# Batched graph attention in fp32: mirrored gram blocks by VectorE squares and a DRAM exchange in place of TensorE transposes

## The chip, the cores and the metric

One core of a Trainium2 chip (trn2). The metric is the device time of one execution in microseconds. The time before is the median of three runs, 1020.04 us (1019.98 to 1020.58).

## The reference

For 16 batches of x (512 x 512, float32), with one adjacency mask and four 512 x 512 weights:

```
z_l = x @ W_lang.T;  z_g = x @ W_grav.T;  v = x @ W_V.T
zn  = z_l / max(norm(z_l), EPS)
A_l = max(zn @ zn.T, 0) * not_eye
sq  = sum(z_g * z_g, -1)
d2  = max(sq + sq.T - 2 * (z_g @ z_g.T), 0)
A_g = exp(-d2 / (2 * sigma * sigma)) * not_eye
K_l, K_g = each of them times the mask, each row divided by its sum (at least 1e-8)
K   = w_l * K_l + (1 - w_l) * K_g
out = layernorm(x + (K @ v) @ W_O.T)
```

Two gram matrices are needed in each batch, z_g @ z_g.T (global) and z_l @ z_l.T (local). Both are symmetric.

## The kernel before, in words

**Precision.** Each fp32 operand of a product is held as a pair, a high part in fp32r (written by ScalarE, `split_hi`, L525) and the rest (written by VectorE, `split_lo`, L660). A product is three matmuls for each of four steps (`product_step`, L283 to L285): 12 matmuls of 512 columns for a row tile of 128 rows.

**Memory.** Four PSUM banks `g_bank` hold a gram matrix, a bank for 128 rows. The other four are a ring: each product of the stream (zg, zl, u, the transposed keys kT, out, and the two rows hsq and r) takes the next one, and TensorE claims it by waiting for `evacuated` (L270). In SBUF, x of a later batch lies in `xb` as blocks that VectorE turns in 32x32 squares into xT (L670); the block loads place the squares such that this is a full transpose (`load_blocks`, L221 to L225).

**Order.** Every engine has its order written out by hand in `batch`, and a loop whose body holds two batches (even and odd) runs over batches 0 to 13; `last_two` does batches 14 and 15. In batch b TensorE does: the global gram of b, zg0 of the next batch, the mirrors and the hsq row, zg1 to zg3, the local gram, zl0, the mirrors and the r row, zl1 to zl3, u0 to u2, kT0, u3, kT1, and the four outputs with kT2 and kT3 between them (L443 to L465). u is x times the product of the weights V and O.

**Mirrors.** Of the 16 blocks (128x128) of a gram matrix ten are computed: four diagonal ones and six others (`OFF_BLOCKS`, from `G_BLOCKS`). VectorE reads the diagonals for the squared norms (`diagonals`, L732). ScalarE copies the six other blocks into `off` (`copy_off`, L563, one instruction for a bank), and TensorE transposes each into its mirrored place in `g_bank` (`mirror`, L318 to L322). Then VectorE writes the exponents' arguments (`exponent`, L753), which needs full banks (`gg_full`) and the half squares as a row; ScalarE takes the exponential (L587). The local gram overwrites the banks, so its row tile i waits for exponent i (`exp_arg`, L399). The local banks are read by `mask_al` (L800) after `gl_full`, and its result is combined with the global part (L823) and transposed (kT).

**Queues.** All DMAs of the loop are issued by SP, in one order: after the last transpose of `xb`, the block load of x[b+2] (4 DMAs of 256 KB, in pieces of 128 bytes); the four stores of y of batch b, each after its rows are normalised (L859); the load of the residual x[b+1] into y (1 MB).

Of the kernel before, what the change touches and what calls it, by code (L numbers as in the profile page):

```python
# [36 lines left out]
F32 = mybir.dt.float32  # L37
# [65 lines left out]
def graph_attention(nc, x, adj, w_lang, w_grav, w_v, w_o, gate_logit, log_sigma, out):  # L103
# [16 lines left out]
    with ExitStack() as ctx:  # L120
# [84 lines left out]

        block = ctx.enter_context(nc.Block())
# [13 lines left out]
        def _(sp):  # L220
# [11 lines left out]
            def load_residual(b):  # L232

                sp.wait_ge(stored, b * (16 * T))
                sp.dma_start(y[:, :, :], x_rows[b]).then_inc(y_loaded, 16)
# [15 lines left out]
            def batch(b, parity, stream):  # L251

                sp.wait_ge(whole_transposed, b * T + 2 * T)
                load_blocks(xb, x_blocks[b + 2], xb_loaded)
                store_rows(b)
                load_residual(b + 1)
# [8 lines left out]
            all_batches(sp, batch, last_two)  # L265
# [3 lines left out]
        def _(pe):  # L269
# [112 lines left out]
            class Steps:  # L382
# [19 lines left out]
                def mirror_g(self, db):  # L402

                    pe.wait_ge(gg_off, (self.b + db) * T + T)
                    mirror(gg_full)
                    pe.wait_ge(hsq_widened, (self.b + db) + 1)
                    self.column_as_rows("hsq", db, hsq_wide)
# [35 lines left out]
            def batch(b, parity, stream):  # L443
                s = Steps(b, stream)

                s.gram_g(0)
                s.project("zg", 0)
                s.mirror_g(0)
                for i in range(1, T):
                    s.project("zg", i)  # L450
                s.gram_l(0)
                s.project("zl", 0)
                s.mirror_l(0)
                s.r_as_rows(0)
# [58 lines left out]
        def _(act):  # L513
# [39 lines left out]
            class Steps:  # L553
# [18 lines left out]

                def widen(self, db, ready, count, col, wide, done):

                    act.wait_ge(ready, count)
                    nc.scalar.activation(wide[:, :, :], col[:, :].unsqueeze(1).to_broadcast([P, P // T, T]),
                                         ACT.Copy).then_inc(done, 1)
# [18 lines left out]
            def until_zl(s):  # L596

                s.copy_off(0, gg_diag, gg_off)
                s.widen_hsq(0)
                s.hi("zg", 1, 0, zg)  # L600
                s.exp(0, 0)
                s.hi("zg", 1, 1, zg)
# [5 lines left out]
                s.copy_off(0, gl_diag, gl_off)  # L608
                s.widen_r(0)
                s.hi("zl", 1, 0, zl)  # L610
                s.hi("zl", 1, 1, zl)
# [4 lines left out]
            def batch(b, parity, stream):  # L616
                s = Steps(b, stream)
                until_zl(s)
# [37 lines left out]
        def _(dve):  # L656
# [62 lines left out]
            class Steps:  # L719
# [12 lines left out]
                def diagonals(self, db, rows_done, factor, col, done, row_tiles=range(T)):  # L732

                    for i in row_tiles:
# [4 lines left out]
                            .then_inc(done, 1)  # L739

# [16 lines left out]
                def exponents_row(self, db):  # L757

                    self.repeat_row("hsq", db)
                    dve.wait_ge(gg_full, (self.b + db) + 1)  # L760
                    dve.wait_ge(evacuated, self.stream.upto(("hsq", db, 0)))
# [100 lines left out]
            def until_zl(s):  # L862

                s.diagonals(0, gg_rows, 0.5, hsq, gg_diag)
                s.lo("zg", 1, 0, zg)
                s.exponents_row(0)
                for i in range(T):
                    s.exponent(0, i)
                s.lo("zg", 1, 1, zg)
# [7 lines left out]
                s.diagonals(0, gl_rows, 1.0, nsq, gl_diag)  # L877
# [12 lines left out]
            def batch(b, parity, stream):  # L890
                s = Steps(b, stream)
                u_next = u[1 - parity]
                until_zl(s)
# [171 lines left out]
```

## Time and profile before

| | |
|---|---|
| median of 3 runs | 1020.04 us |
| span of the profiled execution | 1016.6 us |
| its own time beside the span | not listed apart; the median is 3.4 us above the span |
| TensorE busy | 1002.1 us (99%), clock granted in full |
| VectorE busy | 646.2 us (64%) |
| ScalarE busy | 322.4 us (32%) |
| GpSimd busy | 151.8 us (15%) |
| DMA | 55.04 MB, mean 54 GB/s |
| one batch, from start to start | about 61.3 us |

A busy share says how long an engine had an instruction in it. Matmuls overlap, and their ends are modelled: two matmuls 0.23 us apart are each shown with 0.39 us, so on TensorE distances between starts count, not durations. Wait rows name who ended a wait. A time to landing runs from a DMA's issue on the queue to its semaphore.

### The profile page before, as it was taken

How to read it: one execution, taken by the hardware profiler on the slowest of the kernel's cores; microseconds unless marked ns; L12 is line 12 of the kernel's file. 1: busy time of each engine (PE TensorE's matmuls, PEld its weight loads, DVE VectorE, ACT ScalarE, POOL GpSimd, SP SyncE). 2: the span in 40 equal slices, each digit the busy share in tenths (PEclk: the TensorE clock that was granted, in tenths of full speed). 3: DMA queues.
4: the chain of work that ended last, by engine and by line, in shares of the span. 5: the costliest groups of instructions: out<-in, count | busy, mean ns of one | idle time of the engine just before them, and what ended most of it. 6: DMA issues, size and time to landing. Idle time of an engine off the chain costs nothing.

```text
span 1016.6 us, 15123 instructions
## 1 busy us (share of the span) xinstructions
PE 1002.1 (99%) x5194; PEld 867.0 (85%) x5194; DVE 646.2 (64%) x1786; ACT 322.4 (32%) x632; POOL 151.8 (15%) x155
## 2 busy tenths in 40 slices
PE   9999999999999999999999999999999999999997
PEld 7788888888888888888888889888898888888885
DVE  4565757657485674757757586574856748477488
ACT  4333233232422333233232332324233232242341
POOL 1202111021200212102021100212001121010231
PEclk9999999999999999999999999999999999999999
DMA  8320130403104040140401304031040401403001
GB/s 218 72 43 1 46 80 5 121 0 94 31 21 104 0 117 7 42 84 0 124 0 59 66 11 113 0 97 28 21 103 0 114 11 42 83 0 125 1 21 63
DMA packets 155378, 55.04 MB, mean 54 GB/s; under 512 B 133824, under 2 KB 137920, under 8 KB 155328
## 3 DMA queue, kind: packets, MB, share of 16 engines
q1 hardware_dynamic: 153216, 53.49, 20.9%
q10 hardware_dynamic: 2112, 1.05, 0.4%
q14 instruction: 39, 0.32, 0.1%
q8 instruction: 11, 0.18, 0.1%
HBM read 37.75 MB, written 16.78 MB: 54 GB/s over the span
## 4 chain that ended last, share of the span: by engine, by line
issue 66%; PE 20%; POOL 11%; DVE 2%; POOLq 0%; DMA 0%; ACT 0%; DVEq 0%
POOL mask_r L1014 6%; PE ring L283 5%; PE ring L285 5%; PE ring L284 4%; POOL rstd L1021 3%; PE g_bank L283 2%; PE g_bank L285 2%; PE g_bank L284 2%; POOL r L1008 1%; PE g_bank L278 1%; PE ring L278 1%; POOL u_odd_lo L996 1%; PE g_bank L321 0%; DMA y<-in_x_dram 0%; DVE al L823 0%
## 5 line engine op out<-in xcount | busy, mean ns | idle before, releaser
L660 DVE TENSOR_TENSOR zl_lo<-ring,zl_hi 128x512 fp32r<-128x512 f32 x64 | 44.1, 691 | 117.3 <-ACT zl_hi L525 117.3
L569 ACT ACTIVATE off<-g_bank 128x128 f32<-128x128 f32 (+1 forms) x128 | 40.4, 331 | 227.8 <-DVE diag_out L736 227.3
L1021 POOL TENSOR_TENSOR rstd<-var_eps,neg_half 128x1 f32<-128x1 f32 x64 | 46.0, 719 | 410.2 <-DVE var_eps L855 410.2
L283 PE MATMUL ring<-xT_hi,wgT_hi 128*128 128x512 f32 x256 | 101.6, 397 | 0.0
L283 PE MATMUL ring<-xT_hi,wlT_hi 128*128 128x512 f32 x256 | 101.4, 396 | 0.0
L283 PE MATMUL ring<-wvo_hi,xT_hi 128*128 128x512 f32 x256 | 101.0, 395 | 0.0
L285 PE MATMUL ring<-xT_hi,wlT_lo 128*128 128x512 f32 x256 | 99.9, 390 | 0.0
L285 PE MATMUL ring<-wvo_hi,xT_lo 128*128 128x512 f32 x256 | 99.8, 390 | 0.0
L285 PE MATMUL ring<-xT_hi,wgT_lo 128*128 128x512 f32 x256 | 99.8, 390 | 0.0
L284 PE MATMUL ring<-xT_lo,wgT_hi 128*128 128x512 f32 x256 | 99.8, 390 | 0.0
L284 PE MATMUL ring<-xT_lo,wlT_hi 128*128 128x512 f32 x256 | 99.8, 390 | 0.0
L284 PE MATMUL ring<-wvo_lo,xT_hi 128*128 128x512 f32 x256 | 99.6, 389 | 0.0
L736 DVE SCALAR_TENSOR_TENSOR diag_out<-g_bank,ident 128x128 bf16<-128x128 f32 x128 | 35.2, 289 | 91.8 <-PE g_bank L285 89.0
L1014 POOL TENSOR_TENSOR mask_r<-mask,row 128x512 f32<-128x512 f32 x63 | 79.9, 1300 | 53.4 <-DVE row L748 53.4
L660 DVE TENSOR_TENSOR zg_lo<-ring,zg_hi 128x512 fp32r<-128x512 f32 x64 | 43.8, 688 | 56.8 <-ACT zg_hi L525 56.6
L283 PE MATMUL g_bank<-zg_hi 128*128 128x384 f32 (+1 forms) x256 | 79.2, 309 | 0.0
L285 PE MATMUL g_bank<-zl_hi,zl_lo 128*128 128x384 f32 (+1 forms) x256 | 79.1, 309 | 0.0
L285 PE MATMUL g_bank<-zg_hi,zg_lo 128*128 128x384 f32 (+1 forms) x256 | 79.1, 309 | 0.0
L283 PE MATMUL g_bank<-zl_hi 128*128 128x384 f32 (+1 forms) x256 | 79.0, 309 | 0.0
L284 PE MATMUL g_bank<-zg_lo,zg_hi 128*128 128x384 f32 (+1 forms) x256 | 79.0, 309 | 0.0
L284 PE MATMUL g_bank<-zl_lo,zl_hi 128*128 128x384 f32 (+1 forms) x256 | 79.0, 309 | 0.0
L1008 POOL TENSOR_TENSOR r<-nsq_max,neg_half 128x4 f32<-128x4 f32 x16 | 16.9, 1057 | 375.4 <-DVE nsq_max L781 375.4
(121 smaller groups left out, 2248.8 us busy)
## 6 DMA issues: line engine op xcount, KB each, us to landing
xb<-in_x_dram SPq DMA_DIRECT2D x60, 256.0 KB, 4.7
out_dram<-y SPq DMA_DIRECT2D x60, 256.0 KB, 2.0
y<-in_x_dram SPq DMA_DIRECT2D x14, 1024.0 KB, 5.7
y<-in_x_dram SPq DMA_DIRECT2D x4, 256.0 KB, 5.3
al<-in_L_gnn_W_grav_dram ACTq DMA_DIRECT2D x4, 256.0 KB, 5.9
ag<-in_L_gnn_W_lang_dram SPq DMA_DIRECT2D x1, 1024.0 KB, 9.8
xb<-in_L_gnn_W_V_dram SPq DMA_DIRECT2D x1, 1024.0 KB, 11.9
mask_r<-in_L_gnn_W_O_dram SPq DMA_DIRECT2D x4, 256.0 KB, 9.1
```

What stands on the lines that cost most here:

```text
L278: last = nc.tensor.transpose(bank[:, j * P:(j + 1) * P], blk, ident[:, :])
L283: nc.tensor.matmul(psum, lh, rh, start=k == 0, stop=False)
L284: nc.tensor.matmul(psum, lh, rl, start=False, stop=False)
L285: return nc.tensor.matmul(psum, ll, rh, start=False, stop=k == T - 1)
L569: nc.scalar.activation(off[:, mine[0]:mine[-1] + 1, :], g_bank[i][:, j0 * P:(j0 + len(mine)) * P] .rearrange("p (c n) -> p c n", n=P), ACT ...
L660: nc.vector.tensor_tensor(pair[1][:, i, :], bank[:, :], pair[0][:, i, :].bitcast(F32), ALU.subtract).then_inc(evacuated, 1)
L736: nc.vector.scalar_tensor_tensor(out=diag_out[:, i, :], in0=g_bank[i][:, i * P:(i + 1) * P], scalar=factor, in1=ident[:, :], op0=ALU.mult, ...
L996: nc.gpsimd.tensor_tensor(wv[1][:, k, :], wv_nat[:, k, :], wv[0][:, k, :].bitcast(F32), ALU.subtract).then_inc(wv_split, 1)
L1008: nc.gpsimd.tensor_tensor(r[:, :], nsq_max[:, :], neg_half[:, :], ALU.pow).then_inc(r_ready, 1)
L1014: nc.gpsimd.tensor_tensor(mask_r[:, i, :], mask[:, i, :], row[:, :], ALU.mult)\
L1021: nc.gpsimd.tensor_tensor(rstd[:, i:i + 1], var_eps[:, i:i + 1], neg_half[:, 0:1], ALU.pow)\
```

## The change

In the 14 batches of the loop the mirrors are made without TensorE. After each diagonal VectorE turns the bank's computed blocks beside it in 32x32 squares, from PSUM into `off` (L794 of the changed kernel). When all four banks' blocks of a gram are there, SP stores `off` (384 KB) to a DRAM tensor, waits for that store, and loads it back in four DMAs of 96 KB, one for each quarter of the partitions, which puts the squares into their mirrored places. When these have landed, ScalarE copies the blocks into the banks with four instructions (`copy_mirrors`), where it formerly had four copies out of them. Around that the orders are changed: ScalarE has the copies of the global mirrors after the high part of zg0 and those of the local ones after the high part of zl0; VectorE has the low part of zg1 ahead of the exponents; SP has a loop of its own over single batches, in which the block load of x stands ahead of the y stores, then come the trip of the global blocks, the residual load and the trip of the local blocks. `last_two` keeps TensorE's mirrors.

```diff
@@ SP
+            def turn_off(which, b, rows_done):
+                g = ("g", "l").index(which)
+                sp.wait_ge(rows_done, b * T + T)
+                sp.dma_start(off_turned[g], off_wide).then_inc(off_stored, 16)
+                sp.wait_ge(off_stored, b * 32 + (g + 1) * 16)
+                for d in range(QN):
+                    sp.dma_start(off_wide[d * Q:(d + 1) * Q, :].rearrange("j (b r) -> j b r", b=QN),
+                                 off_by_part[g, d]).then_inc(off_loaded, 16)
+            def load_x(b):
+                sp.wait_ge(whole_transposed, b * T)
+                load_blocks(xb, x_blocks[b], xb_loaded)
+            def turns(b, residual=True):
+                turn_off("g", b, gg_off)
+                if residual:
+                    load_residual(b)
+                turn_off("l", b, gl_off)
-            def batch(b, parity, stream):
-                sp.wait_ge(whole_transposed, b * T + 2 * T)
-                load_blocks(xb, x_blocks[b + 2], xb_loaded)
-                store_rows(b)
-                load_residual(b + 1)
+            def batch(b):
+                load_x(b + 3)
+                store_rows(b)
+                turns(b + 1)
...
-            all_batches(sp, batch, last_two)
+            load_x(2)
+            turns(0, residual=False)
+            with sp.Fori(0, B - 3) as step:
+                batch(step)
+            store_rows(B - 3)
+            load_residual(B - 2)
+            last_two(B - 2, None)
@@ TensorE, batch
                 s.project("zg", 0)
-                s.mirror_g(0)
+                s.hsq_as_rows(0)
...
                 s.project("zl", 0)
-                s.mirror_l(0)
                 s.r_as_rows(0)
@@ ScalarE
+                def copy_mirrors(self, which, done):
+                    act.wait_ge(off_loaded, self.b * (32 * QN) + (16 * QN) * (("g", "l").index(which) + 1))
+                    mirrored = off_wide.rearrange("p (b s i) -> p s b i", b=QN, i=Q)
+                    for j in (1, 2, 3, 0):
+                        mine = [s for s, (_, c) in enumerate(OFF_BLOCKS) if c == j]
+                        i0 = OFF_BLOCKS[mine[0]][0]
+                        last = nc.scalar.activation(
+                            g_bank[j][:, i0 * P:(i0 + len(mine)) * P].rearrange("p (s b i) -> p s b i", b=QN, i=Q),
+                            mirrored[:, mine[0]:mine[-1] + 1, :, :], ACT.Copy)
+                    last.then_inc(done, 1)
...
-                s.copy_off(0, gg_diag, gg_off)
+                if not by_dma:
+                    s.copy_off(0, gg_diag, gg_off)
                 s.widen_hsq(0)
                 s.hi("zg", 1, 0, zg)
+                if by_dma:
+                    s.copy_mirrors("g", gg_full)
+                s.hi("zg", 1, 1, zg)
                 s.exp(0, 0)
-                s.hi("zg", 1, 1, zg)
...
                 s.hi("zl", 1, 0, zl)
+                if by_dma:
+                    s.copy_mirrors("l", gl_full)
                 s.hi("zl", 1, 1, zl)
@@ VectorE
-                def diagonals(self, db, rows_done, factor, col, done, row_tiles=range(T)):
+                def diagonals(self, db, rows_done, factor, col, done, row_tiles=range(T), turned=None):
...
+                        if turned is not None:
+                            mine = [s for s, (a, _) in enumerate(OFF_BLOCKS) if a == i]
+                            j0 = OFF_BLOCKS[mine[0]][1]
+                            nc.vector.transpose(
+                                off_wide.rearrange("p (d s i) -> p s d i", d=QN, i=Q)[:, mine[0]:mine[-1] + 1],
+                                g_bank[i][:, j0 * P:(j0 + len(mine)) * P]).then_inc(turned, 1)
...
                 s.lo("zg", 1, 0, zg)
-                s.exponents_row(0)
+                s.repeat_row("hsq", 0)
+                s.lo("zg", 1, 1, zg)
+                s.exponents_full(0)
                 for i in range(T):
                     s.exponent(0, i)
-                s.lo("zg", 1, 1, zg)
```

TensorE's order in the loop, from the end of zg0 on (`off` in L321 are the six mirrors, `hsq_wide` the row of half squares). Before:

```order
L285 MATMUL ring<-xT_hi,wgT_lo 128x512
L404 REGISTER_ALU
L321 MATMUL g_bank<-ident,off 128x128 x6
L406 REGISTER_ALU
L273 REGISTER_ALU
L420 MATMUL ring<-ident,hsq_wide 128x128
```

and of the change:

```order
L316 MATMUL ring<-xT_hi,wgT_lo 128x512
L440 REGISTER_ALU
L304 REGISTER_ALU
L454 MATMUL ring<-ident,hsq_wide 128x128
L304 REGISTER_ALU
L314 MATMUL ring<-xT_hi,wgT_hi 128x512
```

The six mirrors have gone; the row of half squares follows zg0 directly.

VectorE's order at the loop's head in the changed kernel (the four diagonals of the global gram with the transposes, then the low part of zg0, the row, the low part of zg1):

```order
L794 STREAM_TRANSPOSE off<-g_bank 128x4x32
L710 ISA
L711 TENSOR_TENSOR zg_lo<-ring,zg_hi 128x512
L802 ISA
L803 MEMSET wait_carrier 128x2
L805 STREAM_SHUFFLE row<-ring 128x128 x4
L710 REGISTER_ALU
L711 TENSOR_TENSOR zg_lo<-ring,zg_hi 128x512
L821 REGISTER_ALU
L810 SCALAR_TENSOR_TENSOR ag<-g_bank,hsq,row 128x512 x4
```

The second low part (L711) stood behind the four exponents (L810) and now stands ahead of them.

SP's order in the changed loop, from the last of the four block loads to the jump back:

```order
L230 DMA xb<-in_x_dram 32x64x32
L235 ISA
L236 ISA
L236 DMA out_dram<-y 128x512
...
L261 DMA off_turned<-off 128x768
L262 ISA
L264 DMA off<-off_turned 32x4x192 x4
L240 REGISTER_ALU
L241 ISA
L241 DMA y<-in_x_dram 128x4x512
L261 DMA off_turned<-off 128x768
```

Two trips (L261, L264) stand in the order, with the residual load (L241) between them, all behind the block load and the y stores.

## Rows read from the trace of the kernel before

**Rows 1.** The page, parts 1 and 2: busy time; TensorE's granted clock by slice.

```profile
PE 1002.1 (99%) x5194; PEld 867.0 (85%) x5194; DVE 646.2 (64%) x1786; ACT 322.4 (32%) x632; POOL 151.8 (15%) x155
...
PEclk9999999999999999999999999999999999999999
```

**Rows 2.** Timeline of TensorE, batch 7: start us, us, engine, line, operation.

```profile
494.60 0.40 PE L283 MATMUL ring<-xT_hi,wgT_hi 128*128 128x512 f32 x1
...
497.35 0.82 PE L321 MATMUL g_bank<-ident,off 128*128 128x128 f32 x6
498.00 0.27 PE L420 MATMUL ring<-ident,hsq_wide 128*128 128x128 f32 x1
...
506.30 0.33 PE L283 MATMUL g_bank<-zl_hi 128*128 128x384 f32 x1
```

**Rows 3.** TensorE's waits: waiter, releaser, us in total, times, longest us.

```profile
PE g_bank L321 <- ACT off L569: 3.4, 5, 0.9
```

**Rows 4.** Timeline of VectorE, end of batch 6 and head of batch 7.

```profile
484.67 0.70 DVE L670 STREAM_TRANSPOSE whole<-xb 128x512 f32<-128x512 f32 x1
...
494.80 0.29 DVE L736 SCALAR_TENSOR_TENSOR diag_out<-g_bank,ident 128x128 bf16<-128x128 f32 x1 [1.14 <-PE g_bank L285]
```

**Rows 5.** Timeline of VectorE at the loop's jump back, head of batch 12.

```profile
799.57 0.55 DVE L859 TENSOR_SCALAR y<-y,mv,rstd 128x512 f32<-128x512 f32 x1 [0.44 <-POOL rstd L1021]
803.19 0.29 DVE L736 SCALAR_TENSOR_TENSOR diag_out<-g_bank,ident 128x128 bf16<-128x128 f32 x1 [3.08 <-PE g_bank L285]
...
805.43 0.08 DVE L736 DVE_READ_ACCUMULATOR diag_out<-g_bank,ident 128x1 f32 x1 [1.53 <-issue]
805.53 0.29 DVE L736 SCALAR_TENSOR_TENSOR diag_out<-g_bank,ident 128x128 bf16<-128x128 f32 x1
```

**Rows 6.** Timeline of TensorE, same place.

```profile
802.68 0.40 PE L283 MATMUL ring<-xT_hi,wgT_hi 128*128 128x512 f32 x1
...
806.20 0.88 PE L321 MATMUL g_bank<-ident,off 128*128 128x128 f32 x6 [0.61 <-ACT off L569]
```

**Rows 7.** Groups by line and form: count, busy us, mean ns, idle before.

```profile
L660 DVE TENSOR_TENSOR zg_lo<-ring,zg_hi 128x512 fp32r<-128x512 f32 x64 | 43.8, 688 | 56.8 <-ACT zg_hi L525 56.6
...
L670 DVE STREAM_TRANSPOSE whole<-xb 128x512 f32<-128x512 f32 x60 | 42.0, 701 | 0.1
...
L525 ACT ACTIVATE zg_hi<-ring 128x512 fp32r<-128x512 f32 x64 | 38.1, 595 | 52.2 <-PE ring L285 51.9
...
L569 ACT ACTIVATE off<-g_bank 128x256 f32<-128x256 f32 x64 | 22.9, 383 | 167.3 <-DVE diag_out L736 167.3
...
L576 ACT ACTIVATE hsq_wide<-hsq 128x128 f32<-128x128 f32 x16 | 4.8, 301 | 0.0
```

**Rows 8.** The page, part 6: DMA issues, KB each, median us to landing.

```profile
xb<-in_x_dram SPq DMA_DIRECT2D x60, 256.0 KB, 4.7
out_dram<-y SPq DMA_DIRECT2D x60, 256.0 KB, 2.0
```

**Rows 9.** Timeline of TensorE, batch 0: its first projection after the gram.

```profile
64.12 0.40 PE L283 MATMUL ring<-xT_hi,wgT_hi 128*128 128x512 f32 x1
```

**Rows 10.** Timeline of SP's queue, block load issued with nothing ahead of it.

```profile
61.44 4.99 SPq L224 DMA_DIRECT2D xb<-in_x_dram  x4
```

**Rows 11.** Tile xb in 61 to 67 us: landing times of those four transfers.

```profile
DMA to landing us min/median/max: 3.5/4.3/4.6
```

**Rows 12.** Windows of 1 us: engines' busy us, PEclk, DMA share, GB/s.

```profile
62.00:63.00 1.00, 1.00 (x11) 1.00 (x10) 1.00 (x6) 0.11 (x1) 0.00 (x0) 1.00 0.07 12
...
69.00:70.00 1.00, 1.00 (x6) 0.80 (x5) 0.89 (x3) 0.00 (x0) 0.00 (x0) 1.00 0.01 2
```

**Rows 13.** Window of 0.2 us inside one 256 KB store of y.

```profile
486.00:486.20 0.20, 0.20 (x3) 0.16 (x2) 0.20 (x1) 0.04 (x1) 0.00 (x0) 1.00 1.13 430
```

**Rows 14.** Timeline of VectorE, then of TensorE, before the first key transposes.

```profile
529.41 1.41 DVE L823 SCALAR_TENSOR_TENSOR al<-al,scale_l,ag 128x512 f32<-128x512 f32 x2
...
533.24 0.60 PE L278 MATMUL ring<-ident,al 128*128 128x128 f32 x4
```

More of the change, by code:

```diff
@@ L204, in graph_attention @@
             sem("bn_written"), sem("moments"), sem("var_ready"), sem("rstd_ready"), sem("y_done"))
+        off_stored = sem("off_stored")
+        off_loaded = sem("off_loaded")
+        off_turned = nc.dram_tensor("off_turned", [2, P, len(OFF_BLOCKS) * P], F32).ap()
+        off_by_part = off_turned.rearrange("g (b j) (d r) -> g d j b r", j=Q, d=QN)
+        off_wide = off[:, :, :].rearrange("p s n -> p (s n)")
         block = ctx.enter_context(nc.Block())
@@ L405, in mirror_g, with hsq_as_rows @@
                     mirror(gg_full)
+                    self.hsq_as_rows(db)
+                def hsq_as_rows(self, db):
                     pe.wait_ge(hsq_widened, (self.b + db) + 1)
@@ L594, in scale_ag, with until_zl @@
                             .then_inc(ag_scaled, 1)
-            def until_zl(s):
-                s.copy_off(0, gg_diag, gg_off)
+            def until_zl(s, by_dma=False):
+                if not by_dma:
+                    s.copy_off(0, gg_diag, gg_off)
                 s.widen_hsq(0)
                 s.hi("zg", 1, 0, zg)
+                if by_dma:
+                    s.copy_mirrors("g", gg_full)
+                s.hi("zg", 1, 1, zg)
                 s.exp(0, 0)
-                s.hi("zg", 1, 1, zg)
                 s.exp(0, 1)
@@ L607, in until_zl @@
                 s.hi("zg", 1, 3, zg)
-                s.copy_off(0, gl_diag, gl_off)
+                if not by_dma:
+                    s.copy_off(0, gl_diag, gl_off)
                 s.widen_r(0)
                 s.hi("zl", 1, 0, zl)
+                if by_dma:
+                    s.copy_mirrors("l", gl_full)
                 s.hi("zl", 1, 1, zl)
@@ L617, in batch @@
                 s = Steps(b, stream)
-                until_zl(s)
+                until_zl(s, by_dma=True)
                 for i in range(3):
@@ L759, in exponents_row, with exponents_full @@
                     self.repeat_row("hsq", db)
+                    self.exponents_full(db)
+                def exponents_full(self, db):
                     dve.wait_ge(gg_full, (self.b + db) + 1)
@@ L860, in normalise, with until_zl @@
                                             ALU.subtract, ALU.mult).then_inc(y_done, 1)
-            def until_zl(s):
-                s.diagonals(0, gg_rows, 0.5, hsq, gg_diag)
+            def until_zl(s, by_dma=False):
+                s.diagonals(0, gg_rows, 0.5, hsq, gg_diag, turned=gg_off if by_dma else None)
                 s.lo("zg", 1, 0, zg)
-                s.exponents_row(0)
+                s.repeat_row("hsq", 0)
+                s.lo("zg", 1, 1, zg)
+                s.exponents_full(0)
                 for i in range(T):
                     s.exponent(0, i)
-                s.lo("zg", 1, 1, zg)
                 s.mask_ag(0, 0)
@@ L876, in until_zl @@
                 s.scale_of_ag(0)
-                s.diagonals(0, gl_rows, 1.0, nsq, gl_diag)
+                s.diagonals(0, gl_rows, 1.0, nsq, gl_diag, turned=gl_off if by_dma else None)
                 s.clamp_norms(0)
@@ L892, in batch @@
                 u_next = u[1 - parity]
-                until_zl(s)
+                until_zl(s, by_dma=True)
                 s.lo("u", 1, 0, u_next)
```

## The prediction

> **What bounds the kernel now.** I read the page first [rows 1]. TensorE is busy for 1002.1 of the 1016.6 us of the span, with its full clock granted in all 40 slices; VectorE (64%) and ScalarE (32%) have room. The page's chain of waits ended last names mostly GpSimd and "issue", but those rows stand beside TensorE's work; what decides is the timeline of TensorE, where matmul follows matmul. So two things move the time: work taken off TensorE, and idle time put on it.
>
> In batch 7 [rows 2] the first projection (zg0) starts at 494.60, the six mirrors at 497.35, the row of half squares at 498.00, and the local gram at 506.30. The timeline overstates each matmul, since they overlap (0.82 us for six); what counts is from start to start: 0.65 us for six mirrors. TensorE's waits [rows 3] say that mirrors also waited five times for ScalarE's copies, 3.4 us in all. Where, VectorE's timeline tells. Every second batch is the head of a loop that holds two. At the head of batch 12 VectorE stands still for 3.08 us and then, inside the diagonals, for 1.53 us for which no wait accounts [rows 5], so that its last diagonal ends at 805.8, 3.1 us after zg0 began at 802.68; TensorE idles 0.61 us [rows 6]. In batch 7 the last diagonal ends at 495.1, 0.5 us after zg0 began [rows 4]. The two kinds of batch need separate sums.
>
> **What goes.** The 14 batches of the loop lose 12 mirrors each: 14 x 2 x 0.65 = **18.2 us** off TensorE. Their waits go too, **3.4 us** [rows 3]. The profiled execution has a span of 1016.6 us; the median of 1020.0 is 3.4 us more and includes what lies around the span. I subtract from the median: 1020.0 - 18.2 - 3.4 = 998.4 us, if nothing new waits.
>
> **What comes: the trip of the blocks.** All times below are from the start of zg0. TensorE asks for the first exponent (it frees a bank for the local gram) after 506.30 - 494.60 = 11.70 us, less the mirrors' 0.65: **11.05 us**. Ahead of that stands a chain, each link waiting for the one before.
>
> - VectorE: after each diagonal a transpose. 512 columns take 0.70 us [rows 7], so 256 take about 0.35 and 128 about 0.2. In odd batches only the last one is late: 0.5 + 0.2 = 0.7 us. In even batches the second stop comes after some five instructions, and the new transposes push diagonals behind it: the last diagonal ends at about 3.6 and the last transpose at 3.9 us (3.3 if none is pushed).
> - Store of 384 KB to DRAM: no row has it. Lower bound, 2.0 us for 256 KB [rows 8]; upper, 1.5 times that, 3.0. At the 430 GB/s seen inside a store [rows 13], the extra 128 KB are 0.3: I take 2.4.
> - Four loads of 96 KB, after SP has seen the store land (0.1): at least the 2.0 of a store, at most the 4.6 us of the slowest of four block loads [rows 11]. I take 3.4, next to the 3.5 of the first, which also started on an empty queue. The **trip** is 2.4 + 0.1 + 3.4 = **5.9 us** (4.1 to 7.7).
> - ScalarE: four copies, two at 0.38 and two at about 0.3 = 1.3 us; the rounding of zg1, which now stands behind them, 0.6; VectorE's low part of zg1, which stands ahead of the exponents, 0.7; the first exponent, also 512 columns wide, 0.7 [rows 7]. Together 3.3 us.
>
> Odd batches: 0.7 + 5.9 + 3.3 = 9.9 us, 1.15 before TensorE asks. **Nothing is lost**; the cover is zg0 to zg3, and without it the whole trip would be bare.
>
> Even batches: 3.9 + 5.9 + 3.3 = 13.1 us, **2.0 us late**. Part of that shows earlier: ScalarE widens the half squares after the last diagonal (3.6 + 0.3 = 3.9), but TensorE wants them at 497.35 - 494.60 = 2.75, so it idles 1.2 us there. That is inside the 2.0, not added; it is the floor however fast the trip is (0.7 if no diagonal is pushed). Six such batches (2 to 12): **12.0 us**.
>
> Batch 0: its block load of x is issued at 61.44 and holds SP until 66.43 [rows 10]; packets flow from 62.9 to 69.0 [rows 12]. The new store queues behind them and lands at about 70.5; 3.5 for the loads and 3.3 for the rest give 77.3. TensorE asks at 64.12 + 11.05 = 75.2 [rows 9]. **2.1 us**, once.
>
> **The moved queue.** SP now issues the block load at the tail of each batch, once the last transpose of xb has ended (485.3 [rows 4]), ahead of the y stores. By batch 0 it holds SP for 5.0 us, to 490.3, and its packets run 1.5 to 7.6 us after issue, to 492.9. The four stores follow, each with less than a microsecond of packets, to about 495.7. The last row of y is ready some 2.6 us before zg0 [rows 5], so the stores are out by then. The turned blocks are asked for at 495.3 or later: no backlog. The residual load now leaves behind the first four loads, some 5 us later, with tens of microseconds to spare. The copies before the mirrors (one set of four, 0.38 or less each) leave ScalarE; as many come back.
>
> The local gram makes the same trip under zl0 to zl3 and u0 to u2. The first combined block is written at about 530.1, TensorE transposes it at 533.24 [rows 14]: 3.1 us spare. The missing mirrors take 1.3 of it, and the copies hold ScalarE, by the same links, some 0.9 longer than now. 0.9 is left: nothing lost up to a trip of about 6.8 us.
>
> **Sum:** 998.4 + 12.0 + 2.1 = 1012.5; I say **1012 us**.
>
> **A rule that speaks against the sum, and one that carries it.** TensorE's six mirrors cost 0.65 us [rows 2] against a trip estimated at 5.9 us. The Trainium skill, VectorE: DVE Perf Modes, section "Rules for kernel authors", says to transpose 128x128 blocks on TensorE where the result may go to PSUM, as here. By that rule there is no gain and the time stays at 1020; it is a rival below. Of the stops at the head of even batches [rows 5], Runtime: NRT & Kernel Launch of the Trainium skill, section "Instruction fetch mechanics", says that a taken branch to code outside the small window held on the engine must fetch it first. That agrees with stops in every second batch only, and it means that the changed kernel keeps them; without them my sum would be 998.4 + 2.1 = 1000.5.
>
> **The rivals.**
> - *Short trip, floor only.* The trip is 5.0 us or less. Six floors of 0.7 to 1.2 and at most 1.2 in batch 0: 1003 to 1007 us. For: stores land in 2.0. Against: two transfers in a row and a queue with other traffic.
> - *Even batches do not wait at all,* as code lies differently: about 1000.5 us. Against: the prologue's code is unchanged on VectorE, so the loop's head lies where it did.
> - *All given back:* trip of about 7.0 us. Even batches 3.1 x 6 = 18.6, batch 0 3.2: 1020 us. This is where the rule on transposes comes out true.
> - *Slower: the DRAM trip becomes the bound of every batch.* Place: SP's wait for the store, then ScalarE's wait for the four loads, with the rounding of zg1 and all exponents behind it. From a trip of 7.05 us the odd batches wait too, from 6.8 the local gram's, and each further microsecond costs 14 us. At 7.7 us, both upper bounds: 998.4 + 6 x 3.8 + 3.9 + 7 x 0.65 = 1030 us. For: loads into 32 partitions took up to 4.6 us [rows 11], and a store must be seen to land before its readers start. Against: those moved far more and smaller packets.
> - *The change doesn't do what it says:* excluded for the loop, whose order of TensorE lacks the mirrors; the last two batches keep theirs, and I count no gain there.
>
> **How the numbers follow.** The forecast (trip 5.1 to 6.6, even batches wait, 1007 to 1017) has 0.50; the short trip 0.22; no waits 0.05; given back 0.09; slower 0.14. 0.2% is about 2 us, what a measurement here can tell. Faster: 0.50 + 0.22 + 0.05 = 0.77; same 0.09; slower 0.14. Range: down to the short trip's 1003, up past "given back" to 1023, where the slower case starts.
>
> **What would show it.** In the changed profile: TensorE's busy time down by some 18 us with the clock at full; no mirrors before batch 14; in odd batches no idle time before the local gram; in even ones about 1.2 us before the half squares' row and under 1 us before the local gram, released by VectorE; issue of the store to landing of the last load 5.9 us; ScalarE waiting on the DMA, some 5 us each time. Wrong if odd batches wait too, if the store queues behind the block load in every batch, or if the key transposes wait.

## The result and the profile after

Over 20 runs of each kernel the changed one takes 1015.4 us in the median (1012.46 to 1019.92), the one before 1019.83 us (1018.38 to 1020.58). The ratio is 0.9961, 95% interval 0.9951 to 0.9971: faster by 0.4%. The prediction was 1012 us, range 1003 to 1023. The runs of the changed kernel spread over 7.5 us, those of before over 2.2; what lies behind that is told below.

The profiled execution has a span of 1014.1 us against 1016.6. From its page, parts 1, 5 and 6 (columns as before):

```profile
PE 989.9 (98%) x5026; PEld 852.1 (84%) x5026; DVE 667.9 (66%) x1898; ACT 315.7 (31%) x632; POOL 151.8 (15%) x155
...
L613 ACT ACTIVATE g_bank<-off 128x128 f32<-128x128 f32 (+1 forms) x112 | 30.6, 320 | 105.0 <-DMA off<-off_turned 105.0
...
xb<-in_x_dram SPq DMA_DIRECT2D x60, 256.0 KB, 4.3
out_dram<-y SPq DMA_DIRECT2D x60, 256.0 KB, 2.8
...
off_turned<-off SPq DMA_DIRECT2D x28, 384.0 KB, 2.3
off<-off_turned SPq DMA_DIRECT2D x112, 96.0 KB, 2.2
```

TensorE's busy time is down by 12 us, not by the 18 that were taken off it; that is the first sign that something else costs time on TensorE itself (5.1 us of it are the falls of the clock told below). The store lands after 2.3 us, each load after 2.2. The y stores now land after 2.8 us instead of 2.0 [rows 8]: they queue behind the block load (2.0 again in experiment 10, where the load stands behind them). TensorE's waits:

```profile
PE ring L454 <- ACT hsq_wide L621: 11.4, 6, 2.0
...
PE g_bank L314 <- DVE ag L810: 1.9, 3, 1.4
```

The wait before the row of half squares comes six times, 11.4 us in all; the wait for the first exponent shows in three places with 1.9 us. The first is where most of the loss lies. The timeline at the head of batch 12, VectorE, then ScalarE, then TensorE:

```profile
801.82 0.29 DVE L787 SCALAR_TENSOR_TENSOR diag_out<-g_bank,ident 128x128 bf16<-128x128 f32 x1 [3.12 <-PE g_bank L316]
...
805.01 0.29 DVE L787 SCALAR_TENSOR_TENSOR diag_out<-g_bank,ident 128x128 bf16<-128x128 f32 x1 [1.97 <-issue]
...
805.46 0.25 DVE L787 SCALAR_TENSOR_TENSOR diag_out<-g_bank,ident 128x128 bf16<-128x128 f32 x1
...
805.65 0.31 DVE L794 STREAM_TRANSPOSE off<-g_bank 128x128 f32<-128x128 f32 x1
805.76 0.31 ACT L621 ACTIVATE hsq_wide<-hsq 128x128 f32<-128x128 f32 x1 [13.08 <-DVE diag_out L787]
806.20 0.32 PE L454 MATMUL ring<-ident,hsq_wide 128*128 128x128 f32 x1 [2.05 <-ACT hsq_wide L621]
```

This answers to [rows 5, 6]. VectorE again comes 3.12 us late out of the jump, and then stops again, now for 1.97 us; this second stop ends 3.19 us after the first diagonal began, against 2.24 before. The last diagonal is over at 805.7, ScalarE widens it at 805.76, and TensorE, which was ready before 804.2, gets its row at 806.20. The trip of batch 8, on SP, ScalarE and TensorE in turn:

```profile
559.96 0.33 SPq L261 DMA_DIRECT2D off_turned<-off  x1
562.32 1.75 SPq L264 DMA_DIRECT2D off<-off_turned  x4
...
565.84 1.09 ACT L613 ACTIVATE g_bank<-off 128x128 f32<-128x128 f32 x4 [5.32 <-DMA off<-off_turned]
...
568.87 1.38 ACT L632 ACTIVATE ag<-ag,scal 128x512 f32<-128x512 f32 x2 [1.42 <-DVE ag L810]
568.89 0.44 PE L314 MATMUL g_bank<-zl_hi 128*128 128x384 f32 x1
```

Store issued 559.96, loads from 562.32, copies into the banks from 565.84: a trip of 5.9 us. The local gram starts at 568.89, half a microsecond after the last projection's last matmul has started: 0.3 us late, against 2.07 us before the row.

The third part of the loss needs the granted clock. Windows of 1 us in batch 6 (the column before the last two is the clock):

```profile
435.00:436.00 1.00, 0.00 (x0) 0.00 (x0) 0.59 (x4) 0.00 (x0) 0.00 (x0) 1.00 0.00 0
436.00:437.00 1.00, 0.40 (x2) 0.41 (x3) 0.37 (x4) 0.79 (x2) 0.00 (x0) 1.00 0.02 8
437.00:438.00 1.00, 1.00 (x4) 0.77 (x4) 1.00 (x6) 0.00 (x0) 0.00 (x0) 0.54 0.80 319
438.00:439.00 1.00, 1.00 (x4) 0.81 (x3) 0.55 (x5) 0.00 (x0) 0.00 (x0) 0.50 0.19 74
...
440.00:441.00 1.00, 1.00 (x5) 0.82 (x4) 0.00 (x0) 0.00 (x0) 0.00 (x0) 0.76 0.74 207
441.00:442.00 1.00, 1.00 (x6) 0.82 (x5) 0.00 (x0) 0.00 (x0) 0.00 (x0) 1.00 0.56 164
```

TensorE idles until 436.60, and from about 437.1 to 440.5 only half of its clock is granted (1.2 instead of 2.4 GHz). The profile has three such falls in the loop (from 314.2, 437.1 and 682.8), each 3.4 us long and filled with matmuls, so each costs 1.7 us of TensorE's time; they stand behind idle times of 1.93, 1.96 and 1.87 us. Idle times of 1.69, 1.92 and 2.05 us in batches 2, 8 and 12 have none behind them. In the kernel before, no idle time in the loop is above 0.9 us and no fall occurs there.

The account, from one row of half squares to that of the next batch, over the 14 distances of the loop: 861.8 us before, 860.1 after. A distance without any wait is 61.21 us before and 59.90 after; the last one keeps its global mirrors. So the mirrors took 17.7 us off the distances (and 0.65 off batch 0 ahead of them), the old waits went with 4.9 us, and new idle time came with 15.8 us: 14.1 in the six even batches, 1.7 in batch 0. The falls of the clock add 5.1. They are not wholly extra: in the three batches with a fall nothing waits before the local gram any more, since TensorE asks later. An even batch with a fall lost 3.8 us, one without 2.6, so a fall made it 1.1 us longer.

### The profile page after: what moved, and what is told of

It reads as the page before. It is cut to its first block, busy times and chain, and to the rows that moved or that the text cites. A ratio compares the mean times of both kernels' runs of the same rounds, so it can differ in the third digit from the quotient of the medians.

```text
span 1014.1 us, 15108 instructions
## 1 busy us (share of the span) xinstructions
PE 989.9 (98%) x5026; PEld 852.1 (84%) x5026; DVE 667.9 (66%) x1898; ACT 315.7 (31%) x632; POOL 151.8 (15%) x155
## 4 chain that ended last, share of the span: by engine, by line
issue 66%; PE 19%; POOL 11%; DVE 2%; DMA 1%; POOLq 0%; ACT 0%; SPq 0%; DVEq 0%; ACTq 0%
POOL mask_r L1076 6%; PE ring L314 4%; PE ring L316 4%; PE ring L315 4%; POOL rstd L1083 3%; PE g_bank L314 2%; PE g_bank L316 2%; PE g_bank L315 2%; POOL r L1070 1%; PE ring L309 1%; POOL u_odd_lo L1058 1%; PE g_bank L309 1%; DMA y<-in_x_dram 0%; DVE al L884 0%; DVE al L861 0%
## 5 line engine op out<-in xcount | busy, mean ns | idle before, releaser
L711 DVE TENSOR_TENSOR zl_lo<-ring,zl_hi 128x512 fp32r<-128x512 f32 x64 | 44.1, 690 | 125.0 <-ACT zl_hi L558 125.0
L711 DVE TENSOR_TENSOR zg_lo<-ring,zg_hi 128x512 fp32r<-128x512 f32 x64 | 43.7, 687 | 92.2 <-ACT zg_hi L558 92.2
L315 PE MATMUL ring<-xT_lo,wgT_hi 128*128 128x512 f32 x256 | 102.0, 398 | 0.0
L316 PE MATMUL ring<-xT_hi,wgT_lo 128*128 128x512 f32 x256 | 101.9, 398 | 0.0
L613 ACT ACTIVATE g_bank<-off 128x128 f32<-128x128 f32 (+1 forms) x112 | 30.6, 320 | 105.0 <-DMA off<-off_turned 105.0
```

Of the source, the lines that this page charges most:

```text
L315: nc.tensor.matmul(psum, lh, rl, start=False, stop=False)
L316: return nc.tensor.matmul(psum, ll, rh, start=False, stop=k == T - 1)
L613: last = nc.scalar.activation(g_bank[j][:, i0 * P:(i0 + len(mine)) * P].rearrange("p (s b i) -> p s b i", b=QN, i=Q), mirrored[:, mine[0]: ...
L711: nc.vector.tensor_tensor(pair[1][:, i, :], bank[:, :], pair[0][:, i, :].bitcast(F32), ALU.subtract).then_inc(evacuated, 1)
```

## The experiments

**1 and 2. VectorE's loop written out,** in the changed kernel and in the one before. The same edit in both:

```diff
-            all_batches(dve, batch, last_two)
+            for b in range(B - 2):
+                batch(b, b % 2, Stream(BATCH, b * len(BATCH) + n_pro, b * len(splits(BATCH)) + n_pro,
+                                       b % 2 * len(BATCH) % RING))
+            last_two(B - 2, Stream(LAST, (B - 2) * len(BATCH) + n_pro, (B - 2) * len(splits(BATCH)) + n_pro, 0))
```

> The changed kernel with VectorE's loop over batches written out, so that VectorE has no jump back; nothing else differs. Theory A (VectorE's stops at the loop head set the loss): in even batches TensorE now idles 2.07 us before the row of half squares and some 0.4 us before the local gram; with the stops gone both vanish, as do the falls of the granted clock that follow such idle time (three in the profile, 1.7 us each). Left is batch 0's 1.6 us: 1019.8 - 18.2 - 5.0 + 1.6 = about 998 us, and runs that agree within 1 us. Rival B (the DRAM trip sets the loss): the trip is as long as before, so under 3 us are won, 1012 to 1015 us.

> The kernel before with VectorE's loop written out. Both theories: the waits before the mirrors in even batches go, which the distances of batches in its trace put at 5.0 us in all: about 1014.8 us. It is the baseline for the run without stops: theory A wants 17 to 18 us less mirror time between the two, minus batch 0's 1.6.

Measured: 997.46 us (996.97 to 998.38), ratio to before 0.9783 (0.9770 to 0.9795), and 1014.64 us, ratio 0.9948 (0.9935 to 0.9961). Both as theory A has it. In the first trace every distance from batch 1 on is 59.9 us (the last, with its global mirrors, 60.5), in the second every one 61.2; between the medians lie 17.2 us, between the spans of the two profiles 16.3. The clock falls in neither loop. Batch 7 of the first, SP, ScalarE, VectorE, TensorE:

```profile
487.78 0.33 SPq L261 DMA_DIRECT2D off_turned<-off  x1
490.49 1.75 SPq L264 DMA_DIRECT2D off<-off_turned  x4
...
494.02 1.09 ACT L613 ACTIVATE g_bank<-off 128x128 f32<-128x128 f32 x4 [3.45 <-DMA off<-off_turned]
...
496.26 2.72 DVE L810 SCALAR_TENSOR_TENSOR ag<-g_bank,hsq,row 128x512 f32<-128x512 f32 x4
...
498.07 0.33 PE L314 MATMUL g_bank<-zl_hi 128*128 128x384 f32 x1
```

The trip takes 6.2 us (487.78 to 494.02), the first exponent is written at about 496.9, and TensorE starts the local gram at 498.07, without a wait: 1.1 us of cover, where the prediction had 1.15.

**3. No trip.** Left out is the exchange: ScalarE copies the squares as VectorE turned them, so the mirrored blocks hold wrong values.

```diff
-                sp.wait_ge(rows_done, b * T + T)
-                sp.dma_start(off_turned[g], off_wide).then_inc(off_stored, 16)
...
-                    act.wait_ge(off_loaded, self.b * (32 * QN) + (16 * QN) * (("g", "l").index(which) + 1))
+                    act.wait_ge(gg_off if which == "g" else gl_off, self.b * T + T)
```

> The changed kernel without the exchange through DRAM: SP issues neither the stores nor the loads of the blocks, and ScalarE copies the turned blocks into the banks as soon as VectorE has turned them, so the squares lie in the wrong places. Theory A: the row of half squares comes as late as before in even batches, so 2.07 us x 6 stay, and the falls of the clock with them; only 0.4 x 6 + 1.6 = 4 us go: about 1011 us. Rival B: with the trip everything goes, about 1000 us.

Measured: 1012.02 us (1011.04 to 1018.05), ratio 0.9941 (0.9921 to 0.9961). Without any trip TensorE's wait is the same as with it:

```profile
PE ring L448 <- ACT hsq_wide L615: 11.6, 6, 2.4
```

Without the trip the time is 3.4 us lower; batch 0 and the waits before the local gram are mended, and the profile has one fall of the clock in the loop where the change's has three. So the trip is not what costs most of the time; rival B, under which everything goes, falls.

**4. The row of half squares later.**

```diff
-BATCH = ([("zg", 1, 0), ("hsq", 0, 0), ("zg", 1, 1),
+BATCH = ([("zg", 1, 0), ("zg", 1, 1), ("hsq", 0, 0),
...
                 s.project("zg", 0)
+                s.project("zg", 1)
                 s.hsq_as_rows(0)
-                for i in range(1, T):
+                for i in range(2, T):
...
                 s.lo("zg", 1, 0, zg)
+                s.lo("zg", 1, 1, zg)
                 s.repeat_row("hsq", 0)
-                s.lo("zg", 1, 1, zg)
```

> The changed kernel with the row of half squares one projection later on TensorE (after zg1, in the stream's order too) and VectorE's low part of zg1 ahead of the row. Theory A with the prediction's sum (the row's wait is inside the lateness of the exponents, not added to it): the 2.07 us before the row vanish in even batches and come back as one wait of about 2.5 us before the local gram: 1014 to 1017 us, no gain. Rival C (the row's wait is a loss of its own): 6 x 2.07 = 12 us less, about 1003 us.

Measured: 1038.55 us (1035.38 to 1040.23), ratio 1.0183 (1.0168 to 1.0198): far above both. The wait moved as theory A says, into one piece before the local gram, but by TensorE's rows it is 3.0 to 3.9 us long. One reason is seen in the order: VectorE's four row copies (4 x 0.21 us), which had been done while it waited for ScalarE, now stand between the low part of zg1 and the exponents; that side of the edit I had not priced. And six of the seven pieces come with a fall of the clock, five of these 6.8 us long. Batch 8, timeline of TensorE, then windows of 1 us:

```profile
577.15 0.39 PE L316 MATMUL ring<-xT_hi,wgT_lo 128*128 128x512 f32 x1
581.16 0.69 PE L314 MATMUL g_bank<-zl_hi 128*128 128x384 f32 x1 [3.62 <-DVE ag L812]
```

```profile
579.00:580.00 1.00, 0.00 (x0) 0.00 (x0) 1.00 (x10) 0.00 (x0) 0.00 (x0) 1.00 1.04 406
580.00:581.00 1.00, 0.00 (x0) 0.00 (x0) 0.89 (x3) 0.00 (x0) 0.00 (x0) 0.53 0.15 57
581.00:582.00 1.00, 0.84 (x3) 0.84 (x4) 1.00 (x3) 0.86 (x2) 0.00 (x0) 0.50 0.00 0
...
585.00:586.00 1.00, 1.00 (x5) 1.00 (x4) 1.00 (x3) 0.00 (x0) 0.00 (x0) 0.50 0.00 0
586.00:587.00 1.00, 1.00 (x5) 1.00 (x4) 0.93 (x5) 0.00 (x0) 0.00 (x0) 0.55 0.00 0
587.00:588.00 1.00, 1.00 (x7) 1.00 (x7) 0.92 (x5) 0.00 (x0) 0.00 (x0) 1.00 0.00 0
```

The fall runs from 580.07 to 586.90; its first 1.1 us lie in the idle time, and the 5.7 us of matmuls in it cost 2.9. So the piece costs 3.6 us and the fall another 2.9, together the 6.5 us by which this distance exceeds 59.9. Longer idle time was followed by more: the idle times of about 2 us in the change by a fall of 3.4 us in three of six cases, those of 3.3 to 3.9 us here by one of 3.4 or 6.8 us in all six; the piece of 3.0 us in batch 0 had none. The run misses both expectations and so does not decide between them.

**5. A longer trip,** on the written-out kernel:

```diff
-                sp.dma_start(off_turned[g], off_wide).then_inc(off_stored, 16)
-                sp.wait_ge(off_stored, b * 32 + (g + 1) * 16)
+                for n in range(2):
+                    sp.dma_start(off_turned[g], off_wide).then_inc(off_stored, 16)
+                    sp.wait_ge(off_stored, b * 64 + g * 32 + (n + 1) * 16)
```

> The kernel with VectorE's loop written out, with each trip made longer by a second store of the same 384 KB and a wait for it (2.4 us). Measured without it: the trip is 6.2 us, the first exponent ready 1.1 us before TensorE asks, the first combined block 1.8 us before. Theory A (the trip is covered, by about that much): 1.3 us of new idle time before the local gram and some 0.6 before the key transposes in each of 13 batches, 2.4 in batch 0: 997.5 + 25 = about 1020 us, plus falls of the clock if such idle time brings them. Rival D (the trip is far from deciding, cover of several us): under 1000 us.

Measured: 1030.37 us (1029.57 to 1031.00), ratio 1.0106 (1.0091 to 1.0122). The waits appear in every batch at the two places named:

```profile
PE g_bank L315 <- DVE ag L811: 16.4, 14, 3.6
PE ring L310 <- DVE al L885: 8.3, 14, 0.7
```

About 1.1 us before the local gram and 0.7 before the key transposes in the settled batches, more in the first two; the distances there are 61.9 to 62.2 us, 2.0 to 2.3 above 59.9 where 1.9 was expected. The total is 10 us above the expected 1020, though. That figure was added up too low (13 batches at 1.9 and 2.4 for batch 0 are 27 us, which makes 1024.6); the rest is batch 0, with 4.0 us and one fall of the clock, batch 1, with 2.9, and the excess of the others. The trip has little slack: a store and its wait more, and the change is slower than the kernel before.

**6. Batch 0.**

```diff
-            load_x(2)
-            turns(0, residual=False)
+            turn_off("g", 0, gg_off)
+            load_x(2)
+            turn_off("l", 0, gl_off)
```

> The kernel with VectorE's loop written out, with SP's block load of x[2] behind the first trip in place of ahead of it. If the idle 1.96 us before the first local gram is the store queued behind that load, as the prediction has it, it goes: 995.5 us. If it is something else about the first batch, 997.5 us.

Measured: 996.36 us (995.04 to 996.74), ratio 0.9766 (0.9753 to 0.9779). The medians differ by 1.1 us and the intervals overlap, but the traces are plain: the wait before the first local gram (1.8 us in the row of waits, 1.96 from start to start) is gone, and the first distance falls from 61.99 to 60.13 us.

**7. Diagonals first** (with the loop):

```diff
                             .then_inc(done, 1)
-                        if turned is not None:
+                    if turned is not None:
+                        for i in row_tiles:
                             mine = [s for s, (a, _) in enumerate(OFF_BLOCKS) if a == i]
```

> The changed kernel (with its loop) with the four diagonals ahead of the four transposes. In even batches the last diagonal is then no longer pushed behind VectorE's second stop by transposes: the idle time before the row of half squares falls from about 2.0 to about 0.8 us, but the last transpose comes some 0.5 us later, and so the first exponent. Theory A (the later one of the two counts, idle times are not added): 0.5 us more in even batches, 1015 to 1019 us. Rival C (the row's wait is a loss of its own): 7 us less, about 1008 us.

Measured: 1023.76 us (1023.32 to 1024.30), ratio 1.0039 (1.0025 to 1.0052). TensorE's waits:

```profile
PE ring L454 <- ACT hsq_wide L621: 8.6, 6, 1.9
PE g_bank L314 <- DVE ag L811: 7.4, 7, 1.5
PE ring L454 <- ACT r_wide L621: 4.1, 14, 0.3
```

The wait before the half squares falls to 8.6 us only: with no transposes ahead of it VectorE's second stop begins earlier and lasts 2.3 to 2.5 us, but ends as late as in the change, 3.0 to 3.3 us after the first diagonal. A wait of 7.4 us appears before the local gram. A third one, before the row r, was not expected: the clamp of the local norms now stands behind four transposes, and 0.45 us in each of 14 batches make 6.3 us. The time is 5 us above theory A's range and 16 above rival C's. The run speaks against rival C, but too much moved for it to weigh alone.

**8. The local exchange alone.** TensorE's global mirrors and their copies are put back, and SP makes one trip a batch.

```diff
-                turn_off("g", b, gg_off)
...
-                s.hsq_as_rows(0)
+                s.mirror_g(0)
...
-                s.diagonals(0, gg_rows, 0.5, hsq, gg_diag, turned=gg_off if by_dma else None)
+                s.diagonals(0, gg_rows, 0.5, hsq, gg_diag)
```

> The changed kernel with the exchange for the local gram alone; the global mirrors are again ScalarE copies and TensorE transposes. Theory A (only the global gram stands at VectorE's stops): the 14 sets of local mirrors go without a new wait, 9.1 us, the waits of the kernel before stay, and the clock doesn't fall: 1010 to 1011 us, so less than the whole change. Rival B (each trip costs): 1015 us or more.

Measured: 1014.27 us (1013.36 to 1015.09), ratio 0.9948 (0.9934 to 0.9961): 3 to 4 us above theory A. The wait before the global mirrors, which this kernel shares with the one before, is not 3.4 us but

```profile
PE g_bank L351 <- ACT off L601: 7.8, 6, 1.8
```

though nothing of the exchange touches it. What is new ahead of that place is SP's order. That gave a further theory, E.

**9 and 10. The block load of x, moved.** In the kernel before, put at each batch's tail as the change has it; in the changed kernel, put back behind the first trip and the residual load:

```diff
@@ before
-            def batch(b, parity, stream):
-
-                sp.wait_ge(whole_transposed, b * T + 2 * T)
-                load_blocks(xb, x_blocks[b + 2], xb_loaded)
...
+            def batch(b):
+                load_x(b + 3)
                 store_rows(b)
                 load_residual(b + 1)
@@ changed
             def batch(b):
-                load_x(b + 3)
                 store_rows(b)
                 turns(b + 1)
@@ changed, turns
                     load_residual(b)
+                if load:
+                    load_x(b + 2)
                 turn_off("l", b, gl_off)
...
-            load_x(2)
             turns(0, residual=False)
```

> The kernel before, with nothing of the exchange, but with SP's block load of x at each batch's tail, ahead of the y stores, in a loop over single batches, as the change has it. In the kernel before VectorE's second stop ends 2.24 us after its first diagonal, in the changed kernel and in the runs without a trip or with the local exchange alone some 3.0 to 3.2 us after. Theory E (the moved block load delays the end of the second stop): here too about 3.0, and the wait of TensorE before the mirrors grows from 0.6 to about 1.4 us in even batches: 1019.8 + 6 x 0.8 = 1024 to 1025 us. Rival F (the changed code of VectorE delays it): 2.24 us and 1020 us.

> The changed kernel with its loops, with SP's block load of x back behind the y stores, the first trip and the residual load. Theory E: the second stop ends some 0.9 us earlier in even batches, the idle time before the row of half squares falls from 2.0 to about 1.15 us (the prediction's 1.2), the lateness of the first exponent from 2.5 to about 1.6, batch 0's 1.6 go, and with shorter idle times the clock falls less: 1015.4 - 6 x 0.9 - 1.6 = 1008 us with as many falls, 1004 with none. Rival F: only batch 0's 1.6 go, 1014 us.

Measured: 1023.93 us (1022.51 to 1026.46), ratio 1.0042 (1.0027 to 1.0057), and 1007.14 us (1005.51 to 1007.37), ratio 0.9869 (0.9852 to 0.9885). Theory E holds on both sides, as rival F wants 1020 and 1014. The ninth run, TensorE's waits, then at the head of batch 12 the timeline of VectorE:

```profile
PE g_bank L328 <- ACT off L576: 8.4, 6, 2.0
...
807.41 0.29 DVE L743 SCALAR_TENSOR_TENSOR diag_out<-g_bank,ident 128x128 bf16<-128x128 f32 x1 [3.58 <-PE g_bank L292]
...
807.84 0.29 DVE L743 SCALAR_TENSOR_TENSOR diag_out<-g_bank,ident 128x128 bf16<-128x128 f32 x1
810.52 0.08 DVE L743 DVE_READ_ACCUMULATOR diag_out<-g_bank,ident 128x1 f32 x1 [2.40 <-issue]
```

From the first diagonal to the end of the second stop 3.11 us, against 2.24 in [rows 5], and TensorE's wait before the mirrors is 2.0 us there, the longest of six. Over the six even batches the stop ends 3.0 to 3.1 us after the first diagonal in five and 2.45 us after it in batch 8, where TensorE's wait is the shortest, 0.9 us. In the tenth run the second stop lasts 1.1 to 1.3 us and ends 2.3 to 2.5 us after the first diagonal, as in the kernel before, and TensorE's waits are

```profile
PE ring L454 <- ACT hsq_wide L621: 5.8, 6, 1.1
...
PE g_bank L314 <- DVE ag L810: 0.8, 3, 0.4
```

half of those of the change, with no fall of the clock in the loop. The time is 3 us above the 1004 that was expected for a loop without falls. By the distances of the two profiles the tenth run has 5.6 us less before the rows, 1.5 less in batch 0, and only 3.2 less for the three falls and the waits before the local gram, which come back where no fall hides them.

What the moved load does to VectorE can be followed in the packets of the DMA trace, which holds a queue of the kind "instruction". Pages of the kernel before, of the change and of experiments 1 and 2 in turn, part 3 (packets, MB, share):

```profile
q14 instruction: 39, 0.32, 0.1%
...
q14 instruction: 39, 0.32, 0.1%
...
q14 instruction: 20, 0.16, 0.1%
...
q14 instruction: 19, 0.16, 0.0%
```

Half of the packets go when VectorE's loop alone is written out. Among those that go are two at the head of every even batch, so they are taken here as VectorE's fetches of code. In batch 12 of the kernel before they start at 801.27 and 803.69, in the change at 799.91 and 803.14; each takes 0.3 to 0.4 us. The first diagonal follows the first packet by 1.9 us in both kernels. The second packet comes 2.42 us after the first before, 3.23 us after it in the change, and that is the delay of the second stop. Ahead of it, SP's queue in the change, then windows of 1 us of the change and, last, one of the kernel before:

```profile
792.21 5.17 SPq L230 DMA_DIRECT2D xb<-in_x_dram  x4
797.64 2.96 SPq L236 DMA_DIRECT2D out_dram<-y  x4
...
801.00:802.00 1.00, 1.00 (x8) 0.87 (x7) 0.18 (x1) 0.00 (x0) 0.00 (x0) 1.00 1.05 404
802.00:803.00 1.00, 1.00 (x6) 0.83 (x5) 1.00 (x6) 0.00 (x0) 0.00 (x0) 1.00 0.47 180
...
802.00:803.00 1.00, 1.00 (x10) 0.96 (x9) 0.00 (x0) 0.00 (x0) 0.00 (x0) 1.00 0.03 10
```

The block load's own packets (128 bytes) have ended by 800.0, 0.1 us after the first fetch began. What fills the DMA engines between the two fetches are the y stores (packets of 2 KB) that had queued behind the load. In all six even batches of the change the second fetch starts within 0.01 us of the end of the last store packet, 3.15 to 3.35 us after the first. In the kernel before and in the tenth run the stores have ended by 1.3 us after the first fetch (2.2 in batch 2 of the kernel before), and the second comes after 2.4 to 2.7 us. In batch 8 of the ninth run they end 2.58 us after it, and the second fetch comes after 2.59. So the fetch stood behind the stores that the load had pushed onto the jump. This rests on the times of the packets; no run moved the stores without the load.

**11. Both remedies.** The written-out loop of experiment 1 with the late block load of experiment 10.

> Both remedies: the changed kernel with VectorE's loop written out and the block load late. Without a jump there is no stop for the load to lengthen, so it equals the run with the loop written out and batch 0 mended: 996.4 us within 1 us. If the late block load brings a wait of its own (the local trip queues behind it), it is slower.

Measured: 995.82 us (994.99 to 996.60), ratio 0.9761 (0.9748 to 0.9775). This is the lowest median, 2.4% under the kernel before, where the change as it stood had 0.4%; from experiment 6 (996.36 us) it is not told apart, as the two intervals overlap.

## Why the prediction came out as it did, step by step

*The mirrors' work.* Held: 1.31 us in each distance, as 2 x 0.65.

*The old waits.* Too small. I took the 3.4 us of the row that names TensorE as waiter; the distances between batches, and experiment 2, give 4.9 to 5.2. The matmuls' modelled ends hide part of a wait in that row.

*The trip and its cover in odd batches.* Held: 5.9 and 6.2 us against 5.9, cover 1.1 against 1.15; experiment 5 shows that this cover is all there is. The local gram's trip costs nothing, as forecast.

*The even batches.* The mechanism held, VectorE's stops at the loop's head (experiments 1 to 3), but the step "it is the floor however fast the trip is", with 1.2 us, failed: the wait before the row is 2.0 us, and is most of the 2.35 us that each even batch lost where 2.0 were forecast. The term that was mis-sized is the end of VectorE's diagonals: 3.6 us after zg0 began in the prediction, 4.5 us measured in batch 12. The fault lies in "The moved queue": I asked there whether the block load delays a data transfer, and took it that "the stores are out by then". They are not: their packets run until 803.1, when zg0 has been going for 1.9 us, and VectorE's second fetch of code starts only then. The first stop is as long as before (3.12 us against 3.08); the second ends 3.1 to 3.2 us after the first diagonal instead of 2.2 to 2.5. Alone the moved load made the kernel before 4 us slower (experiment 9); put back, it made the change 8 us faster, of which some 1.5 are batch 0's (experiment 10). With it put back, the last diagonal ends 3.3 to 3.6 us after zg0 began and the wait before the row is 1.0 to 1.3 us from start to start: the 3.6 and the 1.2 of the prediction. The Trainium skill says in Runtime: NRT & Kernel Launch, section "Instruction fetch mechanics", that the sequencer "drives its own DMA queue" to fetch code. The trace agrees: 39 packets of the kind "instruction" on queue 14, and 20 once VectorE's loop is written out.

The two places that the prediction names, "before the half squares' row" and "before the local gram", are thus the right ones; the six even batches lost 14.1 us against 12.0, and without falls it would be about 15.8 (estimate: six times the 2.6 of the three batches that had none).

*Batch 0.* Held: queued behind the block load, 1.7 to 2.1 us against 2.1 (experiment 6).

*The clock.* Missing from the sum. Three falls of 1.7 us in the profiled execution are 5.1 us, of which 3.4 are net. The other executions have no list of falls, but the mean clock that each was granted is on record: 0.993 in the profiled one. One fall of 3.4 us lowers that mean by 0.0017 (estimate: 1.7 of 1014 us). Of the 20 executions the six at 0.997 and above took 1012.5 to 1013.7 us, the six at 0.995 1013.7 to 1015.7, the eight at 0.993 and below 1015.8 to 1019.9. So the spread of 7.5 us goes with the number of falls. The runs of experiments 1, 6, 7, 10 and 11, whose profiled loop has no fall, spread over 1.0 to 1.9 us. Experiment 9, which has none in its profile either, spreads over 4 us, and that goes with the means too: 1022.5 us at 0.999, 1025.1 and 1026.5 at 0.996.

*The sum.* By the distances its terms missed in both directions: 1.5 us more gained from the old waits and 0.4 in batch 0, against 3.8 more lost in even batches without a fall and 3.4 net in the three falls. That is 5.3 us, and the two profiled spans differ by 2.5 us where the sum had 7.5. The medians differ by 4.4, since the executions of either kernel have more or fewer falls. The prediction described a profile "with the clock at full". The two executions of the change with the highest mean clock, 0.999 and 0.998, took 1012.5 and 1012.9 us, next to its 1012; but the kernel before at 0.999 takes 1018.5 to 1019.6, not the 1020.0 that the sum began with. So the gain without falls is about 6 us where 7.5 were forecast, and that the 1012 itself is met so closely is partly luck.

*The rule on transposes* (Trainium skill, VectorE: DVE Perf Modes, "Rules for kernel authors") did not hold here, and the measurement decides: under 11 us of projections the exchange costs no time outside batch 0, and the 17.2 us between experiments 1 and 2 are TensorE's. With each trip longer by a second store and its wait it would have come out true (experiment 5).

## What to carry to other kernels

On an engine that is busy for 99%, taking work off pays only as far as every chain that takes its place ends in time in the worst batch, not in the usual one; look at the batch at the loop's head first. When a DMA is moved, ask not only which data it delays but also which engine jumps back in its loop while it, or what queues behind it, is under way. An idle microsecond of TensorE can cost more than itself, by the clock that is granted afterwards.

## What was not expected of the hardware

VectorE's jump back costs some 3.0 us and a second stop soon after; both go when its loop is written out (experiments 1 and 2). The second one ended 2.2 to 2.5 us after the first diagonal in the kernel before and in experiment 10, and 3.1 to 3.2 us after it in the change, where y stores queued behind a block load of 8192 packets ran until the moment at which VectorE's second packet of code was fetched.

TensorE's granted clock fell to half for 3.4 us after four of the twelve idle times of 1.7 to 2.4 us in the change and experiment 3 (the longest of them, 2.42 us, had none behind it; nor had those of up to 2.0 us in experiments 7 and 9), and for 3.4 or 6.8 us with all six of 3.3 to 3.9 us in experiment 4, in five of them from before the idle time ended. The waits of up to 1.1 us in experiment 10 were followed by none. So the length of an idle time of about 2 us did not tell whether a fall came.
